# Scalar engine: the small q/k tiles' products of two rows made together in every second step

## What was changed

In an even step the scalar engine made products 0 and 1 of q0 and k_rest for row r + 3 at the end. Now an even step makes none of them; the odd step after it makes them (there they are row r + 2) behind square k_rest and ahead of row r + 3's own, which are reordered around the row pair's copies so that a tile's second product 1 comes behind them. The first group of u fills of an odd step (q_rest) is taken at that step's start and no longer amid the squares of the even step before. GpSimd issues its accumulating copies in the matching order.

```diff
@@ in the GpSimd block @@
                     pool.wait_ge(input_copied, DMA * ROWS2)
                 pool.dma_start(out[:, r], result[:, r % 2], accum_op=ALU.add).then_inc(out_stored[r % 2], DMA)
 
-            for r in range(1, ROWS1):
-                add_products(DVE_TILES, r)
+            for r in range(1, 3):
+                for m in DVE_TILES:
+                    add_product(m, r, 1)
+            for r in range(ROWS1):
+                if r + 2 < ROWS1:
+                    add_product("k0", r + 2, 2)
+                if r % 2 and r + 2 < ROWS1:
+                    add_product("q0", r + 2, 1)
+                    add_product("k_rest", r + 2, 1)
+                if r + 3 < ROWS1:
+                    add_product("k0", r + 3, 1)
+                if r % 2 and r + 3 < ROWS1:
+                    add_product("q0", r + 3, 1)
+                    add_product("k_rest", r + 3, 1)
             add_products(STAGE2, 1)
             for r in range(ROWS2 + 1):
                 if r + 2 < ROWS2:
@@ in the scalar engine's block @@
             product("k_rest", 1, 1)
             take_u(first_fills1[n + 6:])
 
-            def take_step(r, fills, after):
+            def take_step(r, fills):
 
                 groups = fill_groups(r, fills)
                 ahead = r + 3 < ROWS1
-                if r == 0 or r % 2 == 0:
-                    take_u(groups[0])
+                take_u(groups[0])
                 take_pixels("k0", r, (0, 1))
                 if r + 2 < ROWS1:
                     end_products(DVE_TILES, r + 2)
@@ -932,33 +943,32 @@
                         product("k0", r + 3, 0)
                         product("k0", r + 3, 1)
                     square("q0", r)
-                    take_u(after)
                     square("k_rest", r)
                     square("q_rest", r)
-                    if ahead:
-                        begin_products(("q0", "k_rest"), r + 3)
                 else:
                     take_u(groups[3])
                     take_pixels("k_rest", r, (0, 1))
                     square("q0", r)
                     take_u(groups[4])
                     square("k_rest", r)
+                    if r + 2 < ROWS1:
+                        begin_products(("q0", "k_rest"), r + 2)
                     if ahead:
                         product("k0", r + 3, 0)
                         product("k0", r + 3, 1)
                         product("q0", r + 3, 0)
-                        product("q0", r + 3, 1)
+                        product("k_rest", r + 3, 0)
                     if r + 1 < ROWS1:
                         take_row_pair(r + 1)
                     if ahead:
-                        product("k_rest", r + 3, 0)
+                        product("q0", r + 3, 1)
                         product("k_rest", r + 3, 1)
                 if r + 2 >= ROWS1:
                     begin_products(STAGE2, r + 3 - ROWS1)
 
             for r in range(ROWS1):
                 if r:
-                    take_step(r - 1, step_fills1[r], fill_groups(r, (step_fills1 + step_fills2[:1])[r + 1])[0])
+                    take_step(r - 1, step_fills1[r])
                 else:
                     take_u(step_fills1[0])
                     begin_products(DVE_TILES, r + 2)
@@ -1002,7 +1012,7 @@
                                          accum_out=soft[:, 2, h:h + 1])
                 ins.then_inc(exps_ready, 1)
 
-            take_step(ROWS1 - 1, step_fills2[0], [])
+            take_step(ROWS1 - 1, step_fills2[0])
 
             act.wait_ge(sums_ready, 1)
             act.activation(nrm[:, 0], sumsq[:, :], ACT.Sqrt).then_inc(roots_ready, 1)
```

## The program it belongs to

```python
def _gn(v, G=32, eps=1e-5):                    # group norm over (2, 192, 256, 256)
    ...
    return ((g - m) / jnp.sqrt(s + eps)).reshape(v.shape)

def _L0_conv_ref(x, qkv_w, dw_w, proj_w, temperature):
    b, c, h, w = x.shape                       # 2, 192, 256, 256
    qkv = jnp.einsum('oc,bchw->bohw', qkv_w, x)
    qkv = jax.lax.conv_general_dilated(qkv, dw_w, window_strides=(1, 1), padding='SAME',
                                       feature_group_count=3 * c, ...)   # 3x3, each channel alone
    q, k, v = jnp.split(qkv, 3, axis=1)
    q = q.reshape(b, HEADS, c, -1)
    k = k.reshape(b, HEADS, c, -1)
    v = v.reshape(b, HEADS, c, -1)
    q = _l2norm(q)
    k = _l2norm(k)
    attn = jnp.einsum('bhcn,bhdn->bhcd', q, k) * temperature
    attn = jax.nn.softmax(attn, axis=-1)
    out = jnp.einsum('bhcd,bhdn->bhcn', attn, v)
    out = out.reshape(b, c, h, w)
    out = jnp.einsum('oc,bchw->bohw', proj_w, out)
    return out

x = x + _L0_conv_ref(_gn(x), ...)
```

## Baseline

| | before |
|---|---|
| three timed runs | 1715.05 us median (1701.76 to 1745.23) |
| profiled execution, time | 1698.74 us |
| profiled execution, span | 1696.9 us (8 cores: 1686.7 to 1696.9) |
| granted TensorE clock, mean of each core | 0.935 to 0.939 |
| busy, of the span | DVE 89%, PE 79%, ACT 65%, PEld 44%, POOL 9% |
| 600 to 800 us (stage 1) | DVE 187.86, PE 174.01, ACT 170.52 us busy of 200; granted clock 0.92 |
| 1200 to 1300 us (change of stages) | DVE 79.72, PE 87.11, ACT 65.60 us busy of 100; granted clock 0.97 |
| chain that ended last | PE 55%, ACT 15%, DVE 15%, DMA 9%, issue 6% |

### Profiler output for the unedited kernel

The page is one execution under the profiler, slowest core; times in us unless marked ns, Lnnn a source line. Parts: engine busy times, 40 slices in busy tenths (PEclk is TensorE's granted clock), DMA queues, the critical chain, the costliest instruction groups (busy, mean ns, idle before and its releaser), DMA issues.

```text
span 1696.9 us, 27084 instructions; the slowest of 8 cores (1686.7 to 1696.9 us)
## 1 busy us (share of the span) xinstructions
PE 1347.8 (79%) x11032; PEld 740.9 (44%) x11032; DVE 1518.5 (89%) x1133; ACT 1107.7 (65%) x2351; POOL 148.1 (9%) x175
## 2 busy tenths in 40 slices
PE   0002988988988988988988988989876699999996
PEld 0001324544544544444444444445432466655675
DVE  5787799898999999899899999999959989999991
ACT  0000558788878889888898888888665455655531
POOL 0000000111111011011011101101000011110110
PEclk9999998988988988989989989989899899999999
DMA  9998375576586576666666756756445388777854
GB/s 304 343 343 293 109 182 117 138 193 149 131 200 149 135 189 149 147 177 149 159 166 148 170 145 160 171 132 161 126 130 144 95 193 200 178 173 171 201 96 65
DMA packets 44620, 287.70 MB, mean 170 GB/s; under 512 B 7760, under 2 KB 8912, under 8 KB 25040
## 3 DMA queue, kind: packets, MB, share of 16 engines
q0 software_dynamic: 24336, 132.66, 40.7%
q1 hardware_dynamic: 20160, 153.31, 26.3%
HBM read 147.00 MB, written 25.18 MB: 101 GB/s over the span
## 4 chain that ended last, share of the span: by engine, by line
PE 55%; ACT 15%; DVE 15%; DMA 9%; issue 6%; SPq 1%; ACTq 0%; POOL 0%; POOLq 0%
PE psum L498 18%; PE psum L572 10%; PE psum L503 9%; DVE conv_mem L1148 8%; PE psum L521 7%; DMA u_mem<-x_img 6%; PE psum L563 6%; ACT product_mem L881 5%; ACT junk L851 3%; DVE qk_mem L1057 3%; ACT qk_mem L830 2%; ACT u_mem L807 2%; ACT conv_mem L881 2%; DVE qk_mem L1148 1%; PE psum L680 1%
## 5 line engine op out<-in xcount | busy, mean ns | idle before, releaser
L1148 DVE SCALAR_TENSOR_TENSOR conv_mem<-u_mem,taps,conv_mem 128x1024 f32<-128x1024 f32 (+1 forms) x599 | 947.2, 1656 | 52.0 <-DMA conv_mem<-product_mem 46.7
L498 PE MATMUL psum<-x_ring,w_main 128*128 128x512 f32 (+1 forms) x1104 | 443.3, 648 | 57.8 <-ACT u_mem L807 51.4
L807 ACT ACTIVATE u_mem<-psum,u_bias 128x512 f32<-128x512 f32 x382 | 242.4, 691 | 158.8 <-PE psum L503 155.3
L1148 DVE SCALAR_TENSOR_TENSOR result<-u_mem,taps,result 128x1024 f32<-128x1024 f32 (+1 forms) x146 | 254.1, 1775 | 34.4 <-ACT u_mem L807 17.0
L881 ACT ACTIVATE product_mem<-u_mem,taps 128x2048 f32<-128x2048 f32 (+1 forms) x153 | 240.9, 1574 | 3.8 <-DMA result<-product_mem 3.8
L498 PEld LDWEIGHTS psum<-x_ring,w_main 128*128 128x128 f32 (+1 forms) x1104 | 136.8, 172 | 240.4 <-ACT u_mem L807 116.4
L503 PE MATMUL psum<-x_ring,w_rest 64*128 64x512 f32 (+1 forms) x1104 | 237.1, 639 | 0.0
L421 POOL DMA_DIRECT2D conv_mem<-product_mem x107 | 92.2, 862 | 1106.3 <-ACT product_mem L881 1096.7
L572 PE MATMUL psum<-qk_mem 128*96 128x192 f32 x1024 | 174.1, 328 | 11.1 <-ACT qk_mem L830 11.1
L572 PEld LDWEIGHTS psum<-qk_mem 128*96 128x96 f32 x1024 | 163.8, 163 | 28.4 <-ACT qk_mem L830 14.6
L563 PE MATMUL psum<-ident,conv_mem 128*128 128x128 f32 x832 | 123.0, 295 | 66.6 <-ACT qk_mem L830 66.6
(11 more groups left out here) (122 smaller groups left out, 1136.4 us busy)
## 6 DMA issues: line engine op xcount, KB each, us to landing
conv_mem<-product_mem POOLq DMA_DIRECT2D x53, 1024.0 KB, 7.9
x_ring<-x_k SPq DMA_DIRECT2D x34, 1536.0 KB, 8.3
u_mem<-x_img SPq DMA_DIRECT2D x23, 2048.0 KB, 19.7
conv_mem<-product_mem POOLq DMA_DIRECT2D x54, 512.0 KB, 5.8
x_ring<-x_v SPq DMA_DIRECT2D x18, 1536.0 KB, 8.4
result<-product_mem POOLq DMA_DIRECT2D x20, 1024.0 KB, 7.9
out_dram<-x_own SPq DMA_DIRECT2D x16, 768.0 KB, 8.5
out_dram<-result POOLq DMA_DIRECT2D x16, 768.0 KB, 15.5
```

The costliest lines, as they stand in the source:

```text
L498: pe.matmul(to, w_main[:, col:col + width], x_ring[:, x_set % 2, s:s + 3:2, :], start=True, stop=False)
L807: ins = act.activation(rows, bank, ACT.Identity, bias=u_bias[:, i:i + 1])
L1148: dve.scalar_tensor_tensor(acc, u[m][:, (g + dy) % 4, :, dx:dx + W], taps[:, i, k:k + 1], acc, ALU.mult, ALU.add).then_inc(taps_done[m], 1)
```

## Timing with the edit

Change in run time: -3.9%.

| | before | after |
|---|---|---|
| timed runs | 1709.52 us median of 4 (1701.76 to 1745.23) | 1641.88 us median of 4 (1629.17 to 1678.39) |
| ratio of the undisturbed runs | | 0.9608, 95% interval 0.9541 to 0.9674 |
| profiled execution: time, spans of the 8 cores | 1698.74; 1686.7 to 1696.9 us | 1652.17; 1614.7 to 1650.2 us |
| granted TensorE clock, mean of each core | 0.935 to 0.939 | 0.953 to 0.972 |
| busy on the slowest core: DVE, PE, ACT | 1518.5, 1347.8, 1107.7 us | 1516.8, 1344.6, 1114.1 us |

The account below looks back on a forecast made before the run. The prediction took the vector engine's 60.6 us of taps a pair, plus a remnant, as the bound. From 1700 us it took 50 of waits, giving 1650, and added a few us back: 1655 us, 8 times in 10 between 1636 and 1690.

Parts of the forecast that it names:

- The first term of the sum: In the row loop, about 50 of the vector engine's 63.6 us of waits go: 15 pairs at 3.3 us.
- the change of stages: A few us given back, together with the later first pair, on top of 1650 us.
- the vector engine becomes the bound at 60.6 us: In the row loop, the vector engine's own taps, 60.6 us plus a remnant, set the pair in place of 64.9 us.
- a stand costs PE twice: Once a pair PE stands 5.55 + 0.98 us behind the scalar engine, then runs slowly; some 9 us, most expected to go.
- the new loop: Odd row's late products: taps 30.3 us, odd step to last product 23.4, copy about 6; 60 us, just under 60.6.

## Review

### Why the prediction was right

The forecast was 1655 us (1636 to 1690), faster; measured were 1641.88 us and a ratio of 0.9608. The mechanism held. The first term of the sum, 50 us, came out as forecast, but by two misses that cancel; a smaller term, the change of stages, had the wrong sign.

- **The main cause.** The scalar engine made four small products, 4.2 us, at the end of each even step, and just there PE had nothing left to do but wait for it: 5.55 us, another 0.98 us behind it, and then a slow stretch in which four matmuls took 3.78 us in place of 1.90. The change puts the products into a gap of 4.57 us in which the scalar engine waited for PE's row pair. The loop of PE and the scalar engine then runs ahead of the vector engine, whose taps set the pair: 60.6 us in place of 64.8 a pair of rows. Between 400 and 1150 us core 1's PE stood 90.4 us for the scalar engine before and 22.2 us after, and now 38.3 us for the vector engine. Putting back only the load (four copies of the same size, read by nobody, at the end of the even step of the changed kernel) brought the pair back to 64.1 us and the time to 0.988 of before. The same copies put into the old kernel's 4.57 us gap cost nothing (0.9993). The moved products without the moved fill of the q_rest tiles' u gave 0.9637 of before; that fill moved alone, 0.9837.

- **Said: the vector engine becomes the bound at 60.6 us.** The 60.6 is right to the tenth, and the remnant of about 1 us that was added to it did not come: on core 1, two rows of taps take 60.6 us without a gap, 200.00 us of 200 are busy, and PE now stands for the vector engine (3.19 and 4.63 us). Taking nine squares of the scalar engine out of each pair of the changed kernel brought nothing more (0.9621); taken out of the old kernel they brought 1.7%. That PE and the scalar engine could by themselves close a pair in 56 to 58 us, as was also said, no run shows.

- **Said: a stand costs PE twice, in waiting and in speed.** The granted clock shows it: before, 351.4 to 355.2 us, right behind a stand of 5.56 us, it was 0.50, the lower of the two levels (1.2 GHz); from 356 to 370 us, with PE busy throughout, 1.00 (2.4 GHz). Columns: stretch, length, busy us of PE, PEld, DVE, ACT, POOL; granted clock, DMA share, GB/s.

```profile
351.40:355.20 3.80, 3.74 (x6) 1.20 (x6) 3.80 (x4) 3.14 (x12) 0.58 (x1) 0.50 1.09 210
356.00:370.00 14.00, 14.00 (x96) 5.91 (x93) 12.93 (x9) 13.31 (x36) 0.00 (x0) 1.00 0.48 144
```

  The Trainium skill (TensorE: Matmul & The Clock Gate, HAM oscillation) says that a PE which waits between bursts of matmuls falls back to the half clock. This trace agrees, by the 0.50 behind the stand. The mean granted clock rose from about 0.937 to 0.969, on the six cores whose clock did not fall early on (below). It rose because PE stood less, and it was the vector engine, not PE, that set the time at the end: after the change PE still loses its clock at some stands for the vector engine (eight transposes 1.97 us in place of 1.09 at 684.67 us), which costs nothing.

- **Said: the new loop closes just under the bound, near 60 us.** The feared loop is an odd row's taps, the pixels of that row, the late small products, their copies, and the next odd row's taps. It closes with little to spare: on core 1 the odd row's second q0 product ran from 706.83 to 707.97 us, such a copy landed 5.9 us after its issue in the median, and the taps began at 717.21 us without a wait, so about 3 us were left by that median. The k_rest product behind it had less: it ended at 710.04 us, its copies took 7.0 us in the median, and its tap began at 718.40, about 1 us later. The copies did crowd: those of 512 KB into conv_mem landed in 6.7 us (core 1) and 8.4 us (core 2) in the median in place of 5.8, and the scalar engine of core 2 stood 40.4 us ahead of products in place of 3.8, 22.5 of them until an earlier copy into conv_mem had been added; on core 1 it was 14.3 us. It had that much to give.

- **Said: 50 of the vector engine's 63.6 us of waits for accumulating copies (240 to 1200 us, core 5) go, as 15 pairs at 3.3 us.** On six cores of the profiled execution 10.4 to 17.4 us were left of 56 to 64, so core for core 41 to 51 us went, 47.5 on core 5. On cores 2 and 3, whose clock had fallen early on (below), 38.5 and 32.8 us were left and 19 and 28 us went. The total was near on the six, by luck in its parts. A pair gained 4.2 us and not 3.3: between 400 and 1150 us the vector engine of those six did not wait at all. In 15 pairs that is 63 us, 13 more than forecast. Against it stands what the forecast put at a few us: a stand of 6.6 to 13.8 us on the six (21.2 and 19.8 on the two) near 285 us, at the first odd row whose products come a step later, with a few us behind it.

- **Said: a few microseconds back at the change of stages. The sign was wrong.** It gave about 20 us more: the vector engine idled 20.3 us of 100 there before, 17.0 of them for the u of the first v rows, and 0.7 now. The reading is this: the late products put the vector engine further behind PE and the scalar engine than before; that lag is paid once near 285 us, and it is returned when stage 2 begins, because the u of the first v rows is there by the time the vector engine asks for it. The changed kernel with the load put back shows the same: its pair is 64.1 us, nearly as long as before, and it too has no stand for u at the change of stages. The old kernel kept that stand in each of its variants, whose products stay in place (12.2 us with fewer squares, 16.1 us with the fill moved, 17.0 us with the copies in the gap). That it is the lag, and nothing else of the moved products, was not tried by itself.

- **The sum.** On core 5 the span fell from 1696.9 to 1627.4 us, 69.5 us: 63.6 - 16.1 = 47.5 of the loop and its first odd row, 19.6 of the change of stages, some 2 us elsewhere. The forecast had 50 less a few. Its time, 1655 us, is 13 us above the measured median, and what it lacks is the change of stages.

### What to carry to other kernels

Look for the place where two engines hand over to each other and each has work in its fixed order that the other does not need yet: move that work out of the seam, into a gap where its own engine waits anyway, and read the gap's length first (4.57 us held 4.2 us for nothing; the same work at the seam cost 3.4 us a pair). A seam that makes PE stand costs more than the stand, so price the slow stretch behind it too. Stop at the next engine's own sum: here 60.6 us of taps in a pair, and from there on less work for the scalar engine brought nothing. Work made later shifts the phase between engines, which is paid once at the start and may come back where the stages change.

### What the runs showed of the hardware that was not expected

PE's clock can fall while PE hardly stands. In the profiled execution of the changed kernel, core 2 from 280 to 340 us (columns as above) and core 1 in the same stretch:

```profile
280.00:340.00 60.00, 57.77 (x279) 30.77 (x280) 37.62 (x26) 47.29 (x106) 6.02 (x7) 0.79 0.61 131
```
```profile
280.00:340.00 60.00, 55.31 (x300) 29.45 (x296) 50.76 (x34) 53.74 (x122) 6.88 (x8) 0.97 0.69 168
```

On core 2 PE was busy 57.8 of 60 us and was granted 0.79; on core 1, 55.3 us and 0.97. Cores 2 and 3 stayed at 0.79 to 0.81 until 400 us, their vector engines stood 21.2 and 19.8 us where core 1's stood 6.6, and they ended at 1650.2 and 1640.9 us against 1614.7: the 8 cores, within 10 us of one another before, are 35 us apart. How much of the longer stand is the clock's is open: in the changed kernel with the load put back a vector engine stood 20.9 us at that row too, with PE's clock at 0.97 in this stretch. The Trainium skill (TensorE: Matmul & The Clock Gate, Seeing it yourself) tells of a limiter that grants 13/16 of the clock, 0.81, when three or more cores of a die run dense matmuls. The level fits, but the page has it take the whole die, and in this execution two cores of a die had it and the other two did not (0.97 and 0.97); here the measurement decides, and what lowered the clock of the two stays open.

Where a stand falls in the order counts beside its length. In the old kernel with only the fill moved, PE stood 5.50 us a pair, as before (5.55), but ahead of matmuls in place of transposes; the transposes then ran at full speed, a second stand of 0.98 us was gone, and the pair was 63.1 us in place of 64.85. And in the old kernel with fewer squares a stand of 3.17 us in place of 5.55 was still followed by eight transposes of 1.97 us and four matmuls of 3.38.
